# Keys and values of a Galerkin attention block: the inverse root as a power on GpSimd, and the value norms on VectorE

## The diff under test

GpSimd now adds epsilon to the square sums and raises the result to the power -0.5, ahead of scaling the keys of the same job. ScalarE's root and VectorE's reciprocal are gone. The values of all jobs but 0 and 1 are scaled on VectorE. VectorE's sum of job t waits for the inverse root of job t-2 instead of the root of job t-2.

```diff
-VALUES_DVE = tuple(range(3, KV_JOBS, 3)) + (KV_JOBS - 1,)
+VALUES_DVE = tuple(range(2, KV_JOBS))
...
+        minus_half = sb("minus_half", [P, 1])
...
+            pool.memset(minus_half[:, :], -0.5)
...
-                def kv_deviation(t):
-
-                    act.wait_ge(kv_summed, jobs_done + t + 1)
-                    if t >= 2:
-                        act.wait_ge(kv_rstdd, jobs_done + t - 1)
-                    act.activation(kv_std[0:T2, t % 2, :], kv_sum[0:T2, t % 2, :], ACT.Sqrt, bias=eps[0:T2, :])\
-                        .then_inc(kv_stdd, 1)
...
-                    if t >= 6:
-                        kv_deviation(t - 6)
...
-                    kv_deviation(t)
...
                     dve.wait_ge(kv_sqd, jobs_done + t + 1)
                     if t >= 2:
-                        dve.wait_ge(kv_stdd, jobs_done + t - 1)
+                        dve.wait_ge(kv_rstdd, jobs_done + t - 1)
...
-                def kv_inverse(t):
-
-                    dve.wait_ge(kv_stdd, jobs_done + t + 1)
-                    if t >= 4:
-                        dve.wait_ge(k_hat, jobs_done + t - 3)
-                        wait_values(dve, t - 4)
-                    dve.reciprocal(kv_rstd[0:T2, t % 4, :], kv_std[0:T2, t % 2, :]).then_inc(kv_rstdd, 1)
...
-                    if t >= 6:
-                        kv_inverse(t - 6)
...
-                    if t <= KV_JOBS:
-                        kv_inverse(t - 1)
...
                 for t in range(KV_JOBS):
+                    pool.wait_ge(kv_summed, jobs_done + t + 1)
+                    if t >= 4:
+                        wait_values(pool, t - 4)
+                    pool.tensor_scalar(kv_std[0:T2, t % 2, :], kv_sum[0:T2, t % 2, :], EPS, None, ALU.add).then_inc(kv_stdd, 1)
+                    pool.wait_ge(kv_stdd, jobs_done + t + 1)
+                    pool.tensor_tensor(kv_rstd[0:T2, t % 4, :], kv_std[0:T2, t % 2, :],
+                                       minus_half[0:T2, :].broadcast_to([T2, BANK // DH]), ALU.pow).then_inc(kv_rstdd, 1)
                     pool.wait_ge(kv_rstdd, jobs_done + t + 1)
                     pool.wait_ge(kc_out, jobs_done + t + 1)
```

## What the kernel has to compute

```python
def _ln(x, g, b):
    mu = jnp.mean(x, axis=-1, keepdims=True)
    var = jnp.mean((x - mu) ** 2, axis=-1, keepdims=True)
    return (x - mu) * jax.lax.rsqrt(var + EPS) * g + b

k = split(h, wk, bk)        # (B, heads, N, DH), N = 56*56, DH = 8
v = split(h, wv, bv)
k = _ln(k, lnk_g[None, :, None, :], lnk_b[None, :, None, :])
v = _ln(v, lnv_g[None, :, None, :], lnv_b[None, :, None, :])
kv = jnp.einsum('bhnd,bhne->bhde', k, v) / N
out = jnp.einsum('bhnd,bhde->bhne', q, kv)
return out.transpose(0, 2, 1, 3).reshape(Bx, N, C) @ wo.T + bo
```

## Where the time went without the edit

| | |
|---|---|
| time, median of 3 runs | 366.77 us (364.03 to 409.1) |
| profiled execution: its time | 365.17 us |
| profiled execution: span of the slowest core | 363.4 us (cores 360.5 to 363.4) |
| granted TensorE clock, by core | 0.991 to 0.999 of full speed |
| busy: TensorE matmuls / VectorE / ScalarE / GpSimd | 335.6 / 241.8 / 220.2 / 90.9 us |
| same, share of the span | 92% / 67% / 61% / 25% |
| chain of waits, by engine | TensorE 76%, VectorE 12%, ScalarE 5% |

### One profiled run, no edit

The page is one execution under the profiler, slowest core; times in us unless marked ns, Lnnn a source line. Parts: engine busy times, 40 slices in busy tenths (PEclk is TensorE's granted clock), DMA queues, the critical chain, the costliest instruction groups (busy, mean ns, idle before and its releaser), DMA issues.

```text
span 363.4 us, 6963 instructions; the slowest of 8 cores (360.5 to 363.4 us)
## 1 busy us (share of the span) xinstructions
PE 335.6 (92%) x2702; PEld 206.7 (57%) x2702; DVE 241.8 (67%) x442; ACT 220.2 (61%) x451; POOL 90.9 (25%) x105
## 2 busy tenths in 40 slices
PE   0999999999988998999989999999997998999994
PEld 0579952248656885434553993237865887444431
DVE  4978568875798958998455457885589776912111
ACT  1179447860489949656365647772168967775660
POOL 2325999400005811334300000000002660110000
PEclk9999999999999999999999999999998999999998
DMA  7831061000000000001010034000000000000111
GB/s 157 272 123 60 14 146 28 0 2 2 0 2 1 4 0 2 0 0 78 0 51 27 17 89 106 2 2 2 2 0 1 3 0 2 0 0 2 77 51 52
DMA packets 4896, 12.48 MB, mean 34 GB/s; under 512 B 896, under 2 KB 3712, under 8 KB 4608
## 3 DMA queue, kind: packets, MB, share of 16 engines
q1 hardware_dynamic: 4864, 12.04, 11.5%
HBM read 5.50 MB, written 3.21 MB: 24 GB/s over the span
## 4 chain that ended last, share of the span: by engine, by line
PE 76%; DVE 12%; ACT 5%; issue 2%; DMA 2%; SPq 0%; DVEq 0%
PE ps L1125 10%; PE ps L1139 10%; PE ps L942 8%; PE ps L957 7%; PE ps L1037 5%; PE ps L1053 4%; PE ps L925 4%; PE ps L1004 3%; PE ps L527 3%; PE ps L1016 3%; PE ps L1044 2%; DMA xin<-in_x_dram 2%; PE ps L1026 2%; DVE tk L1462 2%; PE ps L873 2%
## 5 line engine op out<-in xcount | busy, mean ns | idle before, releaser
L1331 ACT ACTIVATE big<-ps,up_b 128x448 f32<-128x448 f32 x112 | 61.1, 648 | 36.5 <-PE ps L1125 36.4
L1125 PE MATMUL ps<-u_sb,up_w 64*128 64x448 f32 x224 | 50.0, 559 | 2.5 <-ACT u_sb L1311 2.1
L1139 PE MATMUL ps<-big,kept_w 128*64 128x448 f32 x224 | 45.9, 547 | 0.0
L1374 DVE TENSOR_SCALAR big<-ps,kept_w 128x392 f32<-128x392 f32 (+1 forms) x64 | 37.9, 635 | 10.4 <-PE ps L942 9.7
L1209 ACT ACTIVATE big<-ps,kept_w 128x392 f32<-128x392 f32 (+1 forms) x64 | 34.9, 596 | 16.1 <-PE ps L942 14.5
L1624 POOL TENSOR_SCALAR ostage<-u_sb,second_w,y_b 128x448 f32<-128x448 f32 x14 | 18.8, 1343 | 80.5 <-DVE u_sb L1534 57.0
L1125 PEld LDWEIGHTS ps<-u_sb,up_w 64*128 64x128 f32 x224 | 21.1, 186 | 29.0 <-issue 18.6
L1604 POOL MEMSET tk<- 112x8 f32 x14 | 1.6, 113 | 132.1 <-PE ps L1026 132.1
L942 PE MATMUL ps<-parts,l_w 32*128 32x392 f32 (+1 forms) x256 | 33.9, 550 | 0.2 <-DVE big L1374 0.2
L456 DVE SCALAR_TENSOR_TENSOR x<-xin,first_w,x 128x440 f32<-128x440 f32 (+8 forms) x21 | 30.1, 1432 | 0.5
L1037 PE MATMUL ps<-kv_w,flat 128*112 128x256 f32 x112 | 29.6, 390 | 0.0
(11 more groups left out here) (155 smaller groups left out, 625.5 us busy)
## 6 DMA issues: line engine op xcount, KB each, us to landing
parts<-parts SPq DMA_DIRECT2D x24, 98.0 KB, 2.2
xin<-in_x_dram SPq DMA_DIRECT2D x1, 1568.0 KB, 9.1
big<-in_prep_dram SPq DMA_DIRECT2D x1, 1345.0 KB, 13.0
out_dram<-ostage SPq DMA_DIRECT2D x2, 672.0 KB, 3.0
xin<-in_x_dram SPq DMA_DIRECT2D x1, 896.0 KB, 7.5
parts<-parts SPq DMA_DIRECT2D x8, 112.0 KB, 2.3
out_dram<-ostage SPq DMA_DIRECT2D x2, 448.0 KB, 2.5
out_dram<-ostage SPq DMA_DIRECT2D x4, 224.0 KB, 3.0
```

Source lines behind the costliest of these rows:

```text
L1125: pe.matmul(bank(banks[job], CH), up_w[rows, u * P:(u + 1) * P], u_sb[rows, c % U_SLOTS, :], start=True, stop=True).then_inc(up_mm, 1)
L1139: mm = pe.matmul(ps[b * C:(b + 1) * C, down_banks[c], 0:CH], wt["w_down"][:, u * C:(u + 1) * C], m_hid[:, c % 2, 2 * u + b, :], start=(u = ...
L1331: act.activation(m_hid[:, c % 2, j, :], bank(banks[job], CH), ACT.Gelu, bias=up_b[:, j // 2:j // 2 + 1]).then_inc(gelu_out, 1)
L1374: dve.tensor_scalar(f_hid[:, step % 2, c, 0:cols], bank(job % 6, cols), wt["b_l1"][:, CHUNK_OF[c]:CHUNK_OF[c] + 1], 0.0, ALU.add, ALU.max)\
```

## Measured

Slower: a run takes 79.3% more time than it did.

| | before | after |
|---|---|---|
| time, median | 365.81 us (4 runs) | 653.97 us (4 runs, 653.15 to 658.21) |
| ratio | | 1.793, 95% interval 1.780 to 1.806 |
| span of the slowest core, profiled execution | 363.4 us | 652.9 us |
| busy: TensorE / VectorE / ScalarE / GpSimd | 335.6 / 241.8 / 220.2 / 90.9 us | 377.9 / 235.7 / 215.2 / 389.9 us |

The kernel is 79% slower. The ratio leaves out one slow run of the kernel before (409.1 us), which the median of 365.81 us includes. These lines are from the page of the kernel after the change: busy tenths of TensorE and GpSimd over 40 slices of the span with the granted clock, the chain, and two groups (busy us, mean ns of one, idle before and its releaser).

The account below looks back on a forecast made before the run. TensorE was taken to bound the kernel and most of the key/value stretch. From 366.8 us, 2.3 us saved in chase and drain and 1 us given back for the power made 365.5 us, range 361 to 388.

Parts of the forecast that it names:

- I take the power to lie near that: Steady part, GpSimd: the unpriced power takes about the 0.55 us still free per job, costing back half a microsecond a pair.
- The alternative offered for the slow side: Steady part: power of 1 us or more over 64 elements, 14 jobs about 7 us late, 381 us; slower by over 2%: 0.39.
- GpSimd then sets a pace near 2.0 us: Steady part, if the power takes 1 us or more: GpSimd sets the pace per job instead of TensorE's 1.31 us.
- Without VectorE's reciprocals the chase is some 0.9 us shorter: Start of the stretch, 101 to 112.5 us: two reciprocals of 0.46 us each leave VectorE's chain of waits.
- About 0.55 us is still free: GpSimd, steady part: about 0.35 us left under the 1.31 us pace, about 0.55 us with the head start.
- a head start of six jobs: GpSimd, all but idle before 109 us, gains from the lag of six jobs, raising its free time to about 0.55 us.
- The addition over 64 columns: GpSimd, each job: 0.2 us over 64 elements, estimated from 2.5 ns per element.
- 0.25 us saved in the drain: Drain: one accumulating product no longer waits about 0.25 us for the last norms.
- The value norms on VectorE cost nothing: Steady part: value norms, 0.33 us alone, take the place of reciprocals on VectorE that took longer.
- the 2.3 us of savings: Chase and drain: some 0.9 us and about 0.25 us, 1.15 us a pair, 2.3 us for two pairs.

## Looking back

### Why the prediction was wrong

The main cause of the measured outcome: GpSimd's power takes 10.55 us for a tile of 112x64, 28 times, and every other step of keys and values waits behind it. With only that operation turned into a multiplication (which leaves the inverse root out), everything else of the change kept, the kernel took 368.2 us instead of 654.0 us.

Three parts of the stretch of keys and values come up below: the chase at its start, where VectorE still works through the last groups of the second LayerNorm; the steady part, where TensorE took 1.31 us a job before the change; and the drain behind the last key/value products.

- **"I take the power to lie near that" (0.55 us): the step that failed.** The prediction had no row for GpSimd's power and put it at the time it believed GpSimd still had free in each job. It measured 10.55 us, 19 times that. The alternative offered for the slow side, a power of 1 us or more and 381 us, was priced at 1 us, ten times too low as well. What was wrong was to price an operation by the place it has to fit into, or by its engine's other operations: multiplication over the same tile takes 0.29 us. With the power over 32 of the 64 columns it took 5.45 us and the kernel 517.2 us; with 64 of the 112 partitions it still took 10.55 us and the kernel 664.4 us. So a column costs 160 ns, and no less with 64 partitions than with 112, where a column of the multiplication costs 1.6 ns ((0.292 - 0.241) / 32).
- **"GpSimd then sets a pace near 2.0 us": right as a mechanism, wrong in size.** The prediction had said, of its slow side, that the stretch turns from TensorE's pace of 1.31 us a job to GpSimd's once the power is dear. It did: 11.7 to 11.9 us a job (12.2 us in the first two of a pair, whose values GpSimd scales too), made of 10.55 us power, 0.38 us addition, 0.63 to 0.83 us keys and handovers. 28 x 10.55 us is 295.5 us of a loss of 288.2 us; the work of TensorE, ScalarE and VectorE that had filled the stretch now runs beside GpSimd's.
- **Without VectorE's reciprocals the chase is some 0.9 us shorter: right.** With a multiplication in the power's place it was 0.81 us shorter in a pair, on the same core.
- **"About 0.55 us is still free", at a cost of half a microsecond a pair: wrong too.** The prediction gave GpSimd a head start of six jobs. With the multiplication of 0.29 us in the power's place, well below 0.55 us, the steady part and the drain together still became 2.08 us longer a pair. Scaled keys have three buffers, so the fourth job's keys waited 1.15 us for TensorE's first accumulating product, and the head start ended at three jobs. The addition over 64 columns was taken as 0.2 us from a rate per element and measured 0.38 us; its fixed part was left out.
- **0.25 us saved in the drain: wrong.** In that same kernel GpSimd stood in the chain of the drain, with 1.43 us for a job, more than TensorE's 1.31 us in the steady part and much more than TensorE's 0.88 us in the drain before. So the structure of the change, without the price of the power, is no gain: 368.2 against 366.0 us.
- **The value norms on VectorE cost nothing: right in the steady part, but not in the drain.** Moved alone they made the kernel 0.48% slower (367.5 against 366.0 us): VectorE kept a pace of 1.29 us against TensorE's 1.31 us in the steady part, and its last two jobs came late for the drain, 0.89 us a pair.

The range went wrong with the first of these points. The prediction put 381 us on a power of 1 us (366.8 us and 7 us for each of two pairs; the 2.3 us of savings were not taken off there). With 28 powers, each further microsecond of one is 28 us, so its upper end of 388 us stood for a power of 1.25 us, and no row bounded it there.

The prediction did not count one further term. While TensorE waits for GpSimd its granted clock falls to 0.50 of full speed, 1.2 GHz. These are windows of the kernel after the change (length, busy time of each engine, granted clock, DMA share, GB/s):

```profile
131.60:144.00 12.40, 2.91 (x8) 1.96 (x8) 0.86 (x2) 1.08 (x2) 12.24 (x5) 0.50 0.00 0
144.00:156.00 12.00, 2.91 (x8) 1.95 (x8) 1.36 (x3) 1.08 (x2) 11.84 (x4) 0.50 0.00 1
```

TensorE is busy 2.9 of 12 us, at half speed, and while GpSimd sets the pace no product of TensorE stands in the chain. It costs a little at the end of the stretch: from the last accumulating product to the mixing products it is 5.0 us of chain in the first pair (273.38 to 278.37 us) and 5.5 us in the second (585.49 to 590.99 us), before 3.0 us in both (129.11 to 132.13 us in the first). The Trainium skill, "TensorE: Matmul & The Clock Gate", Part 1, says that an idle array is clocked at 1.2 GHz and a busy one at 2.4 GHz. The trace agrees with the two levels: 0.50 granted here, with TensorE busy 2.9 of 12 us, and 1.00 in the steady part before, with it busy all of 12 us (core 4, 112 to 124 us).

### What to carry to other kernels

An operation that no row of a trace has priced on its engine gets a range as wide as ignorance, and the sum is done at both ends; its neighbours' nanoseconds per element say nothing of it. Here the power took 36 times as long as the multiplication over the same tile (10.55 against 0.29 us). Before it goes into a pipelined loop, measure it once on one tile: here 28 instructions decided 288 us. And when a chain of operations is gathered on one engine, add all of that engine's instructions for a job, with their fixed parts, and compare the sum with the pace of the tightest part of the stretch, which here was the drain and not the steady loop. A head start is only as long as the scarcest buffer allows, here three jobs.

### What the runs showed of the hardware

- GpSimd's power with a float32 base and exponent: 160 ns a column plus about 0.34 us for each instruction (10.554 us at 64 columns, 5.446 us at 32), and the same for 64 and 112 partitions. All 28 took 10.552 to 10.559 us. The engine's multiplication in the same form: 0.294 us at 64 columns, 0.241 us at 32. An exponent other than -0.5 was not measured.
- 64 partitions took 10.548 us and 112 took 10.554 us. The Trainium skill, "GPSIMD Engine Reference", section 1, has each of the engine's eight cores serve 16 partitions at 1.2 GHz; the trace agrees on the partitions. Section 3.1 of the same page counts 2.6 cycles per element for its two-input elementwise operations; by its clock, the measured 160 ns of the power are some 190 cycles (an estimate from the page's clock and the measured slope). By the same clock the multiplication's measured slope of 1.6 ns is some 1.9 cycles (an estimate too), below the page's 2.6; for this form the measurement decides.
- The granted clock differs from core to core in one and the same execution of one program. Where TensorE waits for VectorE in the chase, from 108 to 112 us, it was 0.63 on core 7 and 1.00 on core 3 of the kernel before, with TensorE busy 3.05 and 2.69 of 4 us. From VectorE's first work on the second LayerNorm to the first accumulating product core 7 took 22.25 us (92.00 to 114.25 us) and core 3 took 21.32 us (92.28 to 113.60 us), so the fall came with 0.93 us.
- A clock at half speed, for 146 us of the first pair (0.50 from 131.6 to 278 us) and about as long in the second, cost only 2.0 and 2.5 us of chain in the two pairs, since it fell where another engine set the pace.
